# FFN over pairs of slots of one group, with the expert weight matrices as stationary operands

## What was changed

Slots are now taken in pairs of one group. Each group is padded to a multiple of 256 tokens, so there are 35 pairs, 70 slots. The gate and up weights of the pair's group are copied into a ring of two buffers: the high part of gate and both parts of up by ScalarE, the low part of gate by VectorE. A 128 x 128 piece of these weights is the stationary operand, and the 256 tokens of the pair move. The products then come out with the hidden dimension on the partitions, and the down product reads them without a transpose. The expert's weight is applied after the down product, when VectorE adds the row. ScalarE instead of VectorE normalizes the rows (the routing turns the mean into a bias) and takes the high part. The memset of `v_aug` moves from the end of the first FFN into the start of the attention, since the ring lies over `v_aug`, `prob0` and `ffn_space`, and `xn2` is now the source of the zeros for the stacks.

```diff
-SLOTS = NT + GROUPS
+PAIR = 2 * P
+SLOT_PAIRS = (TOK + GROUPS * (PAIR - 1)) // PAIR
+SLOTS = 2 * SLOT_PAIRS
 RING = 12
 AHEAD = 8
...
-        sn = xn[:, 0, 0:2, :]
-        slot_out = norm_space[:, 2 * C:2 * C + RING * XROW].rearrange("p (u c) -> p u c", c=XROW)
-        snT_hi = sb("snT_hi", [P, 2, P], F32R)
-        snT_lo = sb("snT_lo", [P, 2, P], F32R)
+        slot_out = norm_space[:, 0:RING * XROW].rearrange("p (u c) -> p u c", c=XROW)
+        snT_hi = sb("snT_hi", [P, 2, PAIR], F32R)
+        snT_lo = sb("snT_lo", [P, 2, PAIR], F32R)
+        up_ring1 = also("up_ring1", [P, 6, 512], F32R)
         ffn_space = sb("ffn_space", [P, 6 * 512])
...
-        SNT, GATE, UP, HT, Y = bank[0], bank[1:3], bank[3:5], bank[5:7], bank[7]
+        SNT, GATE, UP, Y = bank[0:2], bank[2:4], bank[4:6], bank[6:8]
...
-                zeros = v_aug[64:KMAX, :, :, :].rearrange("p k h c -> p (k h c)")
+                zeros = xn2[64:KMAX, :, :].rearrange("p k c -> p (k c)").unsqueeze(1).to_broadcast(
+                    [KMAX - 64, 8, SEQ])
                 for r in range(2):
                     for stack in (q_stack[r], k_stack[r]):
                         for u in range(2):
-                            sp.dma_start(stack[64:KMAX, u, :, :].rearrange("p h t -> p (h t)").bitcast(F32),
-                                         zeros).then_inc(stacks_ready, 16)
+                            sp.dma_start(stack[64:KMAX, u, :, :].rearrange("p h t -> p (h t)").bitcast(F32).rearrange(
+                                "p (a t) -> p a t", t=SEQ), zeros).then_inc(stacks_ready, 16)
...
                 step(g.memset(att[KMAX:KROWS, :, :, :], TWO_BF16_ONES))
+                step(g.memset(xn2[64:KMAX, :, :], 0.0))
+                pool.sem_inc(fill_ready, 1)
+            def ones_of_values():
                 step(g.memset(v_aug[:, :, :, :], 0.0))
-                pool.sem_inc(fill_ready, 1)
-            def ones_of_values():
-                pool.wait_ge(stacks_ready, 16 * N_FILLS)
...
+                ones_of_values()
 
...
-            ones_of_values()
...
+                first_n = r * SLOT_PAIRS
+                def norm(j):
+                    wait(act, f_snT, first_n + j - 1)
+                    for k in range(2):
+                        s = 2 * j + k
+                        u = s % RING
+                        act.wait_ge(f_load[u], 16 * (loads(r, s) + 1))
+                        row = slot_rows[:, u, :]
+                        ins = s_.activation(sn[:, j % 2, k, :], row[:, 0:C], ACT.Identity, bias=row[:, MEAN:MEAN + 1],
+                                            scale=row[:, RSTD:RSTD + 1])
+                    ins.then_inc(f_sn, 1)
+                def high_half(j):
+                    n = first_n + j
+                    act.wait_ge(f_snT, n + 1)
+                    wait(act, f_up, 2 * (n - 1))
+                    s_.copy(snT_hi[:, j % 2, :], SNT[j % 2][:, 0:PAIR]).then_inc(f_hi, 1)
+                def copy_weights(j):
+                    n = first_n + j
+                    start = group_column(act, j)
+                    wait(act, f_gate, 2 * (n - 1))
+                    s_.copy(gate_ring[:, j % 2, 0, :], gate_s[:, 0, bass.ds(start, EF)]).then_inc(f_ghc, 1)
+                    wait(act, f_up, 2 * (n - 1))
+                    s_.copy(up_ring[j % 2][:, :, :], up_s[:, :, bass.ds(start, EF)]).then_inc(f_upc, 1)
+                def activate(j, e):
+                    n = first_n + j
+                    act.wait_ge(f_gate, 2 * n + e + 1)
+                    wait(act, f_h, 2 * (n - 1) + e + 1)
+                    s_.activation(silu[:, e, :], GATE[e][:, :], ACT.Silu).then_inc(f_silu, 1)
+                act.wait_ge(rt_pos, r + 1)
+                act.wait_ge(weights_lo, 2)
+                copy_weights(0)
+                norm(0)
+                norm(1)
+                high_half(0)
+                norm(2)
+                for j in range(SLOT_PAIRS):
+                    if j + 1 < SLOT_PAIRS:
+                        high_half(j + 1)
+                    activate(j, 0)
+                    if j + 1 < SLOT_PAIRS:
+                        copy_weights(j + 1)
+                    activate(j, 1)
+                    if j + 3 < SLOT_PAIRS:
+                        norm(j + 3)
 
...
+                act.wait_ge(ones_ready, 1)
...
+                step(v_.scalar_tensor_tensor(rows[:, :, MEAN], rows[:, :, MEAN], -1.0, rows[:, :, RSTD], ALU.mult,
+                                             ALU.mult))
...
-                step(v_.tensor_scalar(cnt_i[:, :], cum[:, :, NT - 1:NT].rearrange("p g t -> p (g t)"), float(P - 1), None,
+                step(v_.tensor_scalar(cnt_i[:, :], cum[:, :, NT - 1:NT].rearrange("p g t -> p (g t)"), float(PAIR - 1), None,
                                       ALU.add))
-                step(v_.tensor_scalar(cnt_i[:, :], cnt_i[:, :], 7, 7, ALU.logical_shift_right, ALU.logical_shift_left))
+                step(v_.tensor_scalar(cnt_i[:, :], cnt_i[:, :], 8, 8, ALU.logical_shift_right, ALU.logical_shift_left))
...
+                first_n = r * SLOT_PAIRS
+                def low_half(j):
+                    dve.wait_ge(f_hi, first_n + j + 1)
+                    v_.tensor_tensor(snT_lo[:, j % 2, :], SNT[j % 2][:, 0:PAIR], snT_hi[:, j % 2, :].bitcast(F32),
                                      ALU.subtract).then_inc(f_lo, 1)
 
-                def statistics(s, u):
-                    wait_apart(dve, f_sum, first_n + s + 1)
-                    v_.bn_stats(stats[:, u, :], slot_out[:, u, 0:C]).then_inc(f_stats, 1)
-                def complete(s, u):
-                    wait_apart(dve, f_stats, first_n + s + 1)
-                    v_.bn_aggr(slot_out[:, u, MEAN:RSTD + 1], stats[:, u, :]).then_inc(f_out, 1)
-                norm(0, RING - HEAD, 0)
-                norm(1, RING - HEAD + 1, 0)
-                high_half(0, 0)
-                low_half(0, 0)
-                norm(2, RING - HEAD + 2, 0)
-                def body(i, u):
-                    s, has = slot_stages(i, u)
-                    n = first_n + s
-                    w = u % 2
-                    two_before = has["prev2"] and r == 0
-                    if has["nxt"]:
-                        high_half(s + 1, 1 - w)
-                    if two_before:
-                        statistics(s - 2, (u - 2) % RING)
-                    if has["nxt"]:
-                        low_half(s + 1, 1 - w)
-                    if has["nxt3"]:
-                        norm(s + 3, (u + 3) % RING, i + (u + 3) // RING)
-                    if two_before:
-                        complete(s - 2, (u - 2) % RING)
-                    if has["cur"]:
-                        dve.wait_ge(f_silu, n + 1)
-                        dve.wait_ge(f_up, n + 1)
-                        wait(dve, f_hT, n - 1)
-                        for e in range(EXPERTS):
-                            h = slice(e * 256, (e + 1) * 256)
-                            ins = v_.scalar_tensor_tensor(hid[:, w, h], silu[:, w, h], slot_rows[:, u, W0 + e:W0 + e + 1],
-                                                          UP[w][:, h], ALU.mult, ALU.mult)
-                        ins.then_inc(f_h, 1)
-                    if has["prev"]:
-                        p = (u - 1) % RING
-                        dve.wait_ge(f_y, n)
-                        v_.tensor_tensor(slot_out[:, p, 0:C], slot_rows[:, p, 0:C], Y[:, 0:C],
-                                         ALU.add).then_inc(f_sum if r == 0 else f_out, 1)
-                slot_loop(dve, body)
-                if r == 0:
-                    statistics(SLOTS - 1, RING - 1)
-                    complete(SLOTS - 1, RING - 1)
+                def add_expert(j, e):
+                    n = first_n + j
+                    dve.wait_ge(f_y, 2 * n + e + 1)
+                    if e:
+                        dve.wait_ge(f_half, n + 1)
+                    for k in range(2):
+                        u = (2 * j + k) % RING
+                        row = slot_rows[:, u, :]
+                        before = slot_out[:, u, 0:C] if e else row[:, 0:C]
+                        ins = v_.scalar_tensor_tensor(slot_out[:, u, 0:C], Y[e][:, k * C:(k + 1) * C],
+                                                      row[:, W0 + e:W0 + e + 1], before, ALU.mult, ALU.add)
+                        if e:
+                            ins.then_inc(f_sum if r == 0 else f_out, 1)
+                    if not e:
+                        ins.then_inc(f_half, 1)
+                def statistics(j):
+                    for k in range(2):
+                        u = (2 * j + k) % RING
+                        dve.wait_ge(f_sum, r * SLOTS + 2 * j + k + 1)
+                        v_.bn_stats(stats[:, u, :], slot_out[:, u, 0:C]).then_inc(f_stats, 1)
+                def complete(j):
+                    for k in range(2):
+                        u = (2 * j + k) % RING
+                        dve.wait_ge(f_stats, r * SLOTS + 2 * j + k + 1)
```

(244 more changed lines are left out.)

8 lines of the change are left out of this document (removed).

## The program it belongs to

```python
def ffn(x, macro_w, micro_w, gate_w, up_w, down_w):      # 8192 tokens, 4 groups of 2 experts
    xf = layernorm(x).reshape(T, D)
    macro = sigmoid(xf @ macro_w)                        # one group is chosen, normalized
    micro = sigmoid(einsum('td,gde->tge', xf, micro_w))  # both of its experts, normalized
    w = (macro_full[:, :, None] * micro_full).reshape(T, NUM_EXPERTS)
    gate = silu(einsum('td,edf->tef', xf, gate_w))       # D 128, F 256 for each expert
    up = einsum('td,edf->tef', xf, up_w)
    return einsum('te,tef,efd->td', w, gate * up, down_w)

x = x + 0.5 * ffn(layernorm(x), ...)
x = x + attention(layernorm(x), ...)
x = x + 0.5 * ffn(layernorm(x), ...)
```

## The kernel as it stood

| | |
|---|---|
| median of three runs | 1117.71 us (1116.94 to 1118.95) |
| profiled execution, its own time | 1117.81 us |
| span in its trace | 1116.0 us |
| PE busy | 925.1 us, 83% |
| DVE busy | 789.0 us, 71% |
| ACT busy | 551.2 us, 49% |
| POOL busy | 602.0 us, 54% |
| share of PE in the chain that ended last | 54% |
| mean granted clock | 0.944 |

### One profiled run, no edit

The page is one execution under the profiler, slowest core; times in us unless marked ns, Lnnn a source line. Parts: engine busy times, 40 slices in busy tenths (PEclk is TensorE's granted clock), DMA queues, the critical chain, the costliest instruction groups (busy, mean ns, idle before and its releaser), DMA issues.

```text
span 1116.0 us, 25900 instructions
## 1 busy us (share of the span) xinstructions
PE 925.1 (83%) x7836; PEld 693.4 (62%) x7836; DVE 789.0 (71%) x3880; ACT 551.2 (49%) x1348; POOL 602.0 (54%) x746
## 2 busy tenths in 40 slices
PE   7736999999936888988888888888884399999996
PEld 7724888888713555665565655556552278888884
DVE  5595666666656788888888888888875855556553
ACT  5432334333312577776676767676672333333332
POOL 4045666666431566665655555665331566666662
PEclk9999999999955999999999999999996589999998
DMA  9074111111085334434443333344300611111110
GB/s 276 1 156 107 43 43 47 46 42 45 23 206 134 98 92 111 117 103 114 111 106 106 98 102 98 93 112 109 94 3 0 158 42 43 42 43 46 44 40 15
DMA packets 77995, 92.40 MB, mean 83 GB/s; under 512 B 9412, under 2 KB 68492, under 8 KB 72616
## 3 DMA queue, kind: packets, MB, share of 16 engines
q1 hardware_dynamic: 69160, 73.62, 25.4%
q0 software_dynamic: 8704, 17.13, 5.6%
HBM read 58.88 MB, written 30.22 MB: 80 GB/s over the span
## 4 chain that ended last, share of the span: by engine, by line
PE 54%; DVE 23%; ACT 9%; DMA 6%; issue 5%; POOL 1%; SPq 1%; POOLq 0%; ACTq 0%; DVEq 0%
PE bank L1413 11%; DVE bank L1180 10%; PE bank L1367 6%; PE bank L1369 6%; PE bank L1368 5%; PE bank L1378 5%; ACT prob L854 4%; DMA q_stack<-negmaxT 4%; PE bank L1437 3%; DVE k_stack L1061 3%; PE bank L1499 2%; DVE maxs L1180 2%; PE bank L1318 2%; PE bank L1483 2%; PE bank L1442 2%
## 5 line engine op out<-in xcount | busy, mean ns | idle before, releaser
L1180 DVE CUSTOM_DVE_ANT_0 bank<-bank,mask_qk 128x256 f32<-128x256 f32 (+1 forms) x1024 | 331.4, 392 | 83.9 <-PE bank L1462 78.9
L655 POOL TENSOR_SCALAR_AFFINE_SELECT prob<-prob 128x512 f32<-128x512 f32 x256 | 158.6, 635 | 205.4 <-ACT prob L854 205.0
L854 ACT ACTIVATE prob<-bank 128x512 f32<-128x512 f32 x384 | 219.4, 606 | 44.7 <-PE bank L1478 28.9
L1146 DVE SCALAR_TENSOR_TENSOR ffn_space<-ffn_space,prob,bank 128x256 f32<-128x256 f32 x272 | 118.6, 478 | 146.0 <-ACT ffn_space L763 142.9
L759 ACT COPY ffn_space<-bank 128x256 f32<-128x256 f32 x272 | 88.0, 376 | 251.1 <-PE bank L1378 251.1
L599 POOL DMA_INDIRECT prob<-token_rows,ids x136 | 140.0, 1030 | 48.0 <-issue 44.3
L1413 PE MATMUL bank<-down_s,ffn_space 128*128 x1088 | 153.7, 285 | 1.3 <-ACT ffn_space L759 1.3
L1413 PEld LDWEIGHTS bank<-down_s,ffn_space 128*128 128x128 f32 x1088 | 131.9, 191 | 24.2 <-issue 22.0
L1180 DVE DVE_READ_ACCUMULATOR2_ANT maxs<- 128x1 f32 x1024 | 146.0, 143 | 0.0
L1478 PE MATMUL bank<-q_stack,k_stack 98*128 98x256 bf16 x512 | 100.1, 278 | 13.3 <-DMA q_stack<-negmaxT 12.5
L1462 PE MATMUL bank<-k_stack,q_stack 96*128 96x256 bf16 x512 | 98.0, 285 | 11.7 <-DMA k_stack<-qk_parts 9.3
(11 more groups left out here) (179 smaller groups left out, 1850.2 us busy)
## 6 DMA issues: line engine op xcount, KB each, us to landing
q_stack<-qk_parts SPq DMA_DIRECT2D x32, 576.0 KB
k_stack<-qk_parts SPq DMA_DIRECT2D x96, 192.0 KB
qk_parts<-ffn_space SPq DMA_DIRECT2D x64, 192.0 KB, 2.3
token_rows<-rows SPq DMA_DIRECT2D x16, 528.0 KB, 8.8
rows<-x SPq DMA_DIRECT2D x8, 520.0 KB, 7.2
rows<-in_x SPq DMA_DIRECT2D x8, 512.0 KB, 7.1
prob<-token_rows,ids POOLq DMA_INDIRECT x136, 2.6
x<-norm_space,ids POOLq DMA_INDIRECT x68, 2.3
```

Source lines behind the costliest of these rows:

```text
L655: g.affine_select(out=some, in_=some, compare_op=ALU.is_ge, fill=0.0, base=0, pattern=[[0, 4], [1, P]], channel_multiplier=-1).then_inc(pr ...
L854: s_.activation(dst, src[:, :], ACT.Exp).then_inc(st_free, 1)
L1146: ins = v_.scalar_tensor_tensor(hid[:, w, h], silu[:, w, h], slot_rows[:, u, W0 + e:W0 + e + 1], UP[w][:, h], ALU.mult, ALU.mult)
L1180: ins = v_.tensor_tensor_reduce(src[:, j * keys:(j + 1) * keys], src[:, j * keys:(j + 1) * keys], mask_qk[:, 0:keys], 1.0, LEAST, ALU.add, ...
```

## On the chip

Slower: a run takes 24.3% more time than it did.

The kernel after takes 1390.15 us (median of 4 runs, 1386.94 to 1393.37) against 1118.33 us: 1.243 times the time of before, 95% interval 1.239 to 1.248. It is 272 us slower; 12 us less were forecast.

A forecast was written before the change was run, and what follows sets the result against it. TensorE was taken to pace the old FFNs and POOL the new: 8 us less per FFN, 16 in all, minus about 5 of costs, leaves 11 or 12, so 1106 us from 1118.33, range 1088 to 1124.

The forecast's parts named there:

- 5.4 to 5.45 us per pair: Both FFN stages: expected time of a pair of slots, just above POOL's 5.3 us and TensorE's 5.2.
- an exposed weight load: FFN products: new stationary not hidden behind 256 columns, 0.16 us each, pair 6.0, kernel about 1145; slower overall 0.20.
- TensorE's saving: FFN stages: eight hidden transposes (0.88 us) removed per pair, products at 0.125 us, so 5.2 us per pair instead of 5.8.
- POOL as the next limit: FFN stages: POOL's gathers and scatters then limit the pace, 2.66 us per slot, 5.3 per pair.
- somewhat below 5 us, with little slack: FFN stages: work per pair counted for VectorE and ScalarE after weighting, additions, copies and norms move.
- 8 us per FFN: Each FFN stage: gain expected from 35 pairs at 5.42 us, 190 us in all; 16 us for both.
- the term for before: Each FFN of the old kernel: 34 pairs of slots at TensorE's 2.91 us per slot, about 198 us.
- its own term: Each FFN of the new kernel: 35 pairs at 5.42 us, 190 us.
- the 5 us put against the gain: Costs set against the 16 us: another vector step per routing, a wider sort, a drain by pairs, about 5 us.

## Looking back

### Why the prediction was wrong

**Main cause.** The kernel is 272 us slower because the change makes its look-ahead too short by one pair, not because the new products are slow. With the gathers eight slots ahead, ScalarE normalizes pair j+3 ahead of its activations of pair j+1, and the last row gather for it can start only behind the scatter of pair j-1. One loop then runs once per pair:

1. VectorE completes a pair;
2. scatter, gather, scatter, gather on POOL, about 1.33 us from one start to the next;
3. 2.6 us from the issue of the last gather to its arrival;
4. ScalarE normalizes, takes the high half, and does silu, two weight copies and silu again;
5. VectorE multiplies and completes the next pair.

The waits of the kernel after, 150 to 350 us, in which 17 or 18 pairs pass (time in total, times, longest):

```profile
ACT pv_s L740 <- DMA prob<-token_rows,ids: 132.4, 35, 5.9
DVE snT_lo L1107 <- ACT snT_hi L748: 128.5, 18, 7.6
POOL x L599 <- DVE norm_space L1138: 114.5, 18, 6.5
```

ScalarE waits for a gather (twice per pair), VectorE for ScalarE and POOL for VectorE (once each). The chain of waits, 204 to 213 us, shows the end of step 2, steps 3 to 5, and no TensorE:

```profile
204.53 1.02 POOL x L599
205.55 0.31 issue
205.85 2.61 DMA prob<-token_rows,ids
...
208.49 0.02 ACT pv_s L740
...
209.63 0.61 ACT gate_ring L754
210.24 0.94 ACT up_ring L756
211.19 0.51 ACT ffn_space L762
211.69 0.02 issue
211.72 0.69 DVE ffn_space L1145
212.41 0.16 DVE norm_space L1138 x2
```

The loop is 11.4 us long in the first FFN. In the second, which takes no statistics, it closes earlier, over the low half and the expert addition, and is 9.1 us long. Before, a pair of slots took 5.8 us at its steady pace.

With the gathers ten slots ahead and nothing else changed, the kernel took 1089.9 us, 300 less. With nine it took 1223.8, the loop being shorter by one gather and one scatter, 8.66 and 6.46 us. With eight, but the normalization one pair later in ScalarE's queue, it took 1125.8 us. And the kernel before, with six slots ahead, falls into such a loop too: 5.2 us per slot instead of 2.9 in its first FFN, 1262.3 us in all. These last three are single runs.

**The step that failed** is the one that took the busiest engine for the pace: "5.4 to 5.45 us per pair", from TensorE at 5.2, POOL at 5.3, ScalarE and VectorE below 5. All four are what the engines need for their own work; what set the pace was the loop of waits, at 11.4 us per pair in the first FFN and 9.1 in the second, so that the FFNs took 391.5 and 313.8 us (from the first gather to the last scatter) where 190 were forecast for each. The prediction counted no loop of waits across engines, though the diff has all of it: a unit of two slots, `norm(j + 3)`, `AHEAD = 8`, and `complete(j - 1)` as VectorE's last step of turn j. The range was then too narrow on the slow side: the one way to a slower kernel that it named, an exposed weight load, would have given 1145 us, and it didn't happen.

**TensorE's saving: right.** The products of 256 columns were taken at 0.125 us each and run at 0.12 at full clock, the weight loads hidden; the eight transposes are gone, and a pair costs TensorE some 5.1 us where 5.2 were forecast. The Trainium skill, in "TensorE: Matmul & The Clock Gate", section Back-to-back issue gap, says that the spacing of a stream of loads and products is set by both, pipelined. The traces agree in kind: with loads of 0.19 us beside them, the products of 256 columns follow one another every 0.12 us. The section's figure of about 131 ns at 512 columns is not what this kernel's products took, which is 0.23 us in float32r; the measurement decides.

**The lower clock is a consequence.** The granted clock was 0.80 in 350 to 450 us of the kernel after, with TensorE busy 58% of it. With ten slots ahead, and no other change, it was 1.00 in 150 to 250 us, with TensorE busy 90%. A down product took 2.07 us (at 210.94, granted clock 0.50) instead of 1.05 (at 202.84, granted clock 1.00), but TensorE doesn't appear in the chain of waits of the kernel after from 140 to 460 us, nor from 1200 to 1212 us in the second FFN, so that cost nothing there.

**POOL as the next limit: right for the second FFN only.** With ten slots ahead its pairs take 5.31 us, POOL's four transfers following one another at 1.33 us, where 5.3 were forecast. In the first FFN the pairs take 5.4 and 6.0 us in turn, with some longer ones, 5.8 on average away from the ends. Two of them take 11.4 us, as long as the loop of eight slots ahead, which now spans two pairs. The chain of waits in 200 to 216 us holds the gather, ScalarE's copies and some 4.5 us of TensorE, so how much of the 5.8 is the loop and how much the engines' work isn't shown.

**VectorE and ScalarE** were forecast "somewhat below 5 us, with little slack". With ten slots ahead VectorE was busy 3.7 us per pair in the first FFN and 3.2 in the second, ScalarE 3.7 in both: they had more room than forecast.

**The size of the gain behind the loop: too small.** Against before, the kernel with ten slots ahead gained 26.5 us, where 11 or 12 were forecast for the sum. The forecast had 8 us per FFN; from first gather to last scatter the first FFN gained 4.9 us and the second 22.7. One part of the miss is the term for before: 34 pairs at 5.8 us are 198 us, while its stages took 220 and 217. Beside filling and draining, its scatters show one interval of some 4.3 us and one of 3.2 in each ring of twelve, where 2.9 was taken for all, some 10 us per FFN. The first FFN of the new kernel fell short of its own term too, 215 us against 190: ScalarE still waited 68.5 us in all for gathers at its normalizations in 90 to 304 us. Of the 5 us put against the gain, for routing, sort and drain, 1 us shows outside the two stages; the drain lies inside them and wasn't measured by itself.

**The order in ScalarE's queue** is what turned a late gather into late activations. One silu's input was complete at 203.0 us, and it ran at 209.1, only after the normalization (205.9 and 208.5). The Trainium skill, in "TensorE: Matmul & The Clock Gate", section Architectural detail: the array is 16× 32×32, not 1× 128×128, says that the queues of ScalarE and VectorE are strictly first in, first out; the trace agrees, with no activation between 200.3 and 205.9 us. The Trainium skill, in "DMA: Bandwidth & Descriptors", section Anatomy of one DMA — SWDGE (gpsimd) path, puts a fixed cost of about 2 us on a transfer issued by GpSimd, mostly the wait for the confirmed write. This kernel's gathers took 2.6 us from issue to arrival, and the measured value is the one in the loop.

**What stays open.** Between the FFN stages the kernel after took 6 us longer than before (589.4 against 583.4 us, last scatter to first gather of the next); with ten slots ahead and the same code there it was 583.5, so the new code between the stages doesn't cost it, and no run here explains it.

### What to carry to other kernels

When a pipeline's unit doubles, recount every look-ahead in the new unit: eight slots that were enough for one slot at a time are too few for pairs, because the release comes in pairs as well. Before summing busy times, follow one buffer around: which event lets the next load be issued, which in-order queue waits for that load, and whether that queue stands ahead of the event of the next turn; the length of that loop divided by the turns it spans is a floor beside that of each engine. Here the loop showed as no engine above 68% busy in either FFN, and as the same three waits in every turn, on engines that wait for each other.

### What the runs showed of the hardware

That an engine at half clock can cost nothing was not expected. In the kernel after TensorE ran at a granted clock of 0.80 on average in 350 to 450 us, and one of its down products took 2.07 us at a granted clock of 0.50 where another took 1.05 at 1.00, but the chain of waits went past it. With ten slots ahead the granted clock was 1.00 (150 to 250 us), without any change to TensorE's instructions.
